# FFN first products with tokens as rows, rows scaled and turned back, and an attention norm centred in its weights

**Trace summary.** How to read it: one execution, slowest core, us unless ns; L and a number is a source line. 1 busy time by engine, 2 the same in 40 slices (tenths; PEclk the granted TensorE clock), 3 DMA queues, 4 the chain that set the end, 5 groups by cost and what they waited for, 6 DMA issues and landing times.

```text
span 606.9 us, 10623 instructions
## 1 busy us (share of the span) xinstructions
PE 579.0 (95%) x3429; PEld 498.7 (82%) x3429; DVE 529.8 (87%) x1204; ACT 405.0 (67%) x619; POOL 418.1 (69%) x393
## 2 busy tenths in 40 slices
PE   7999999999999999999999999999999999999995
PEld 6787889788897879878897888978799787987885
DVE  4689898898988989898997998989898898989797
ACT  3774666848767567766768487684876757786742
POOL 5776666777765876658668687568767596776774
PEclk9999999999999999999999999999999999999999
DMA  9103001400032000500004000240004100030001
GB/s 263 45 2 133 7 2 56 153 2 1 1 124 83 0 0 28 162 17 0 0 35 173 0 0 0 79 128 0 0 0 158 49 0 0 35 105 0 2 0 71
DMA packets 11461, 29.02 MB, mean 48 GB/s; under 512 B 2592, under 2 KB 4272, under 8 KB 11440
## 3 DMA queue, kind: packets, MB, share of 16 engines
q1 hardware_dynamic: 11408, 28.74, 14.0%
q10 hardware_dynamic: 32, 0.02, 0.0%
HBM read 20.37 MB, written 8.39 MB: 47 GB/s over the span
## 4 chain that ended last, share of the span: by engine, by line
PE 67%; DVE 11%; issue 7%; ACT 7%; POOL 6%; DMA 1%; ACTq 0%; POOLq 0%; DVEq 0%
PE bank L1525 18%; PE bank L1652 9%; PE bank L1531 9%; PE bank L1641 7%; PE bank L1663 5%; PE bank L1598 5%; PE bank L1617 3%; PE bank L1625 2%; PE bank L1608 2%; ACT fw L651 2%; DVE fw L944 2%; POOL gl L264 2%; ACT L651 2%; POOL hTl L269 2%; POOL sqs L426 1%
## 5 line engine op out<-in xcount | busy, mean ns | idle before, releaser
L264 POOL TENSOR_TENSOR gl<-fw,gh 128x512 fp32r<-128x512 f32 x80 | 102.9, 1301 | 41.5 <-DVE gh L958 33.5
L641 ACT ACTIVATE fw<-bank,b1c 128x512 f32<-128x512 f32 x96 | 62.1, 685 | 71.8 <-PE bank L1531 71.8
L426 POOL TENSOR_TENSOR sqs<-fw 128x512 f32<-128x512 f32 x48 | 62.4, 1299 | 64.7 <-ACT fw L641 64.2
L269 POOL TENSOR_TENSOR hTl<-hT,hTh 128x512 fp32r<-128x512 f32 x40 | 59.6, 1506 | 38.1 <-DVE hTh L962 36.8
L944 DVE SCALAR_TENSOR_TENSOR fw<-bank,b1c,rb 128x512 f32<-128x512 f32 x96 | 68.4, 747 | 15.7 <-ACT rb L647 15.4
L651 ACT ACTIVATE fw<-fw,vec 128x512 f32<-128x512 f32 x96 | 74.5, 808 | 10.9 <-DVE fw L944 10.4
L1652 PE MATMUL bank<-K,XN 128*128 128x256 f32 x256 | 61.5, 379 | 0.0
L401 POOL TENSOR_TENSOR rsf<-vef,neghalf 128x4 f32<-128x4 f32 x48 | 50.3, 1049 | 14.1 <-DVE vef L935 12.6
L1652 PEld LDWEIGHTS bank<-K,XN 128*128 128x128 f32 x256 | 46.8, 190 | 6.4 <-issue 0.2
L401 POOL TENSOR_TENSOR rs<-ve,neghalf 128x2 f32<-128x2 f32 (+1 forms) x48 | 40.0, 835 | 13.7 <-DVE ve L1052 6.4
L452 POOL TENSOR_TENSOR qTl<-eq,qTh 128x512 fp32r<-128x512 f32 x32 | 43.8, 1368 | 4.4 <-DVE qTh L1015 4.4
(11 more groups left out here) (170 smaller groups left out, 1703.7 us busy)
## 6 DMA issues: line engine op xcount, KB each, us to landing
X<-in_L_attn_x_dram SPq DMA_DIRECT2D x16, 512.0 KB, 6.3
RES<-in_L_attn_x_dram SPq DMA_DIRECT2D x16, 512.0 KB, 4.4
out_dram<-RES SPq DMA_DIRECT2D x14, 512.0 KB, 2.8
XNB<-in_L_ffn_qweights_dram SPq DMA_DIRECT2D x2, 512.0 KB, 7.0
out_dram<-RES SPq DMA_DIRECT2D x4, 256.0 KB, 2.0
RES<-in_L_ffn_qweights_dram SPq DMA_DIRECT2D x1, 512.0 KB, 8.7
Y<-in_L_ffn_lora_a_dram SPq DMA_DIRECT2D x4, 96.0 KB, 4.8
Wp<-in_L_attn_Wq_dram SPq DMA_DIRECT2D x1, 256.0 KB, 5.0
```

The lines of the kernel that those rows point to most:

```text
L264: engine.tensor_tensor(gl[:, h, m, :], fw[:, h, m, :], gh[:, h, m, :].bitcast(F32), ALU.subtract).then_inc(g_low[h][m], 1)
L269: engine.tensor_tensor(hTl[m][:, half(h)], hT[m][:, half(h)], hTh[m][:, half(h)].bitcast(F32), ALU.subtract).then_inc(h_low[h][m], 1)
L426: pool.tensor_tensor(sqs[:, h, :], fw[:, h, 0, :], fw[:, h, 1, :], ALU.add).then_inc(sqs_ready[h], 1)
L641: act.activation(fw[:, h, m, :], FB[h][m][:], ACT.Square, bias=b1c[:, m, j:j + 1]).then_inc(sq_ready[h], 1)
```

**Timings so far.**

| | value |
|---|---|
| time, median of 3 runs | 608.97 us (608.55 to 609.83) |
| span of the profiled execution | 606.9 us |
| busy: PE, PEld | 579.0 us (95%), 498.7 us (82%) |
| busy: DVE, ACT, POOL | 529.8 us (87%), 405.0 us (67%), 418.1 us (69%) |
| mean ns of one: square (L641), sum of squares (L426), power (L401, 128x4) | 685, 1299, 1049 |
| mean ns of one: reduction (L932), copy of the spread rstd (L647) | 697, 595 |
| mean ns of one: multiply (L944), GELU (L651) | 747, 808 |
| mean ns of one load of ScalarE's function table (L651) | 1283 |
| chain that ended last | PE 67%, DVE 11%, issue 7%, ACT 7%, POOL 6% |

**Reference program.**

```python
xn = _layernorm(x, axis=-1)
# attention branch, from xn
q = elu(split_heads(xn @ Wq + bq)) + 1.0
k = elu(split_heads(xn @ Wk + bk)) + 1.0
k = k / sqrt(sum(k * k, axis=-1) + EPS)
out = merge_heads((q @ k.T) @ split_heads(xn @ Wv + bv)) @ Wo + bo
y = xn + out
attn = (y - mean(y)) / sqrt(var(y) + EPS) * gamma + beta
# FFN branch, from xn: W_l = dequant(q_l, scale_l) + lora_b_l @ lora_a_l
h = xn
for blk in range(3):
    i0, i1 = 2 * blk, 2 * blk + 1
    y = h @ W[i0].T + biases[i0]
    y = layernorm(y) * ln_gamma[blk] + ln_beta[blk]
    y = gelu(y)
    h = (y @ W[i1].T + biases[i1]) + h
return x + attn + h
```

**Change tried.** The first products are made with tokens as rows: the data tile is the stationary operand and 256 features of the weights move, so a bank holds two tiles of 128 tokens x 256 features. VectorE adds a bias row on the way out of the bank, ScalarE squares each tile of 128 x 256 with a sum into one column, GpSimd adds epsilon and takes the power, VectorE and GpSimd each scale two of the four tiles of a half, and TensorE transposes them back for the GELU, which reads the bank. The attention's last weights and its bias are centred once, so that the mean of y is zero; ScalarE sums the squares of y in place of VectorE's statistics. The splits into high and low parts are dealt anew to VectorE, ScalarE and GpSimd, the banks get a fixed list of uses each, loads of ScalarE's function tables are placed by hand, and the orders of all engines are new. The core of the diff:

```diff
+        def normalise(engine, i, h, j, p):
+            engine.wait_ge(frstd_ready[h], nth(i, NBLK, j))
+            engine.sem_inc(rstd_seen)
+            for t in (2 * p, 2 * p + 1):
+                ins = engine.tensor_scalar(yb[:, h, t, :], yb[:, h, t, :], rsf[:, h, t:t + 1], None, ALU.mult)
+            ins.then_inc(xhat_ready[h], 1)
...
+        def q_lower(engine, i, h, m):
+            engine.wait_ge(q_high[h][m], nth(i, 1, 0))
+            engine.tensor_tensor(qTl[m][:, half(h)], eq[:, m, :], qTh[m][:, half(h)].bitcast(F32), ALU.subtract
+                                 ).then_inc(q_low[h][m], 1)
...
+        def scale_gamma(engine, i, p, at):
+            engine.wait_ge(ysq_ready, nth(i, NT, 2 * p + 1))
+            if at == HEAD:
+                engine.wait_ge(w_gamma, 16)
+            engine.tensor_tensor(Y[:, p % 2], Y[:, p % 2], gamma_r[:].unsqueeze(1).broadcast_to([P, 2, D]), ALU.mult
+                                 ).then_inc(z_ready[p], 1)
...
-            def add_squares(i, h, j):
-                pool.wait_ge(sq_ready[h], nth(i, NBLK * NC, j * NC + NC - 1))
-                pool.tensor_tensor(sqs[:, h, :], fw[:, h, 0, :], fw[:, h, 1, :], ALU.add).then_inc(sqs_ready[h], 1)
             def ffn_root(i, h, j):
+                pool.wait_ge(ybsq_ready[h], nth(i, NBLK * HT, j * HT + HT - 1))
+                pool.tensor_tensor(vef[:, h, :], msf[:, h, :], eps_ffn[:], ALU.add).then_inc(fvar_ready[h], 1)
                 pool.wait_ge(fvar_ready[h], nth(i, NBLK, j))
                 rstd(rsf[:, h, :], vef[:, h, :], HT).then_inc(frstd_ready[h], 1)
...
             def ln2_root(i, p):
+                t = slice(2 * p, 2 * p + 2)
+                pool.wait_ge(ysq_ready, nth(i, NT, 2 * p + 1))
+                pool.tensor_tensor(ve2[:, t], ms2[:, t], eps_att[:], ALU.add).then_inc(ln2_var, 1)
                 pool.wait_ge(ln2_var, nth(i, NT // 2, p))
-                rstd(rs2[:, 2 * p:2 * p + 2], ve2[:, 2 * p:2 * p + 2], 2).then_inc(ln2_rstd, 1)
+                rstd(rs2[:, t], ve2[:, t], 2).then_inc(ln2_rstd, 1)
...
-            def square(i, h, j, m, at):
+            def ffn_square(i, h, j, p):
+                act.wait_ge(yb_ready[h][p], nth(i, NBLK, j))
+                for t in (2 * p, 2 * p + 1):
+                    act.activation(gl[:, h, p, t % 2 * D:(t % 2 + 1) * D], yb[:, h, t, :], ACT.Square, scale=1.0 / DEPTH,
+                                   accum_out=msf[:, h, t:t + 1]).then_inc(ybsq_ready[h], 1)
+            def gelu(i, h, j, m, at):
+                n, count = filled(i, ("t", h, j, m), at)
+                act.wait_ge(full[n], count)
                 if at == HEAD:
-                    act.wait_ge(vecs_ready, 3)
-                    if j == NBLK - 1:
-                        act.wait_ge(shift_out, 2)
-                act.wait_ge(ffn_full[h][m], nth(i, 2 * NBLK, 2 * j))
-                act.activation(fw[:, h, m, :], FB[h][m][:], ACT.Square, bias=b1c[:, m, j:j + 1]
-                               ).then_inc(sq_ready[h], 1)
-            def rb_copy(i, h, j, at):
-                r, n = rotating(i, ("rs", h, j), at)
-                act.wait_ge(rot_full[r], n + 1)
-                act.activation(rb[:, h, :], RB[r][:], ACT.Copy).then_inc(rb_ready[h], 1)
-            def gelu(i, h, j, m):
-                act.wait_ge(yn_ready[h], nth(i, NBLK * NC, j * NC + m))
-                act.activation(fw[:, h, m, :], fw[:, h, m, :], ACT.Gelu, bias=lnb[:, m, j:j + 1],
+                    act.wait_ge(vecs_ready, 1)
+                act.activation(fw[:, h, m, :], bank[n][:], ACT.Gelu, bias=lnb[:, m, j:j + 1],
                                scale=lng[:, m, j:j + 1]).then_inc(g_ready[h], 1)
...
+            def y_square(i, p):
+                act.wait_ge(y_ready, nth(i, NT // 2, p))
+                for t in range(2):
+                    act.activation(K[:, 2 * p + t, :], Y[:, p % 2, t, :], ACT.Square, scale=1.0 / DEPTH,
+                                   accum_out=ms2[:, 2 * p + t:2 * p + t + 1]).then_inc(ysq_ready, 1)
...
-            def ffn_var(i, h, j, at):
-                r, n = rotating(i, ("var", h, j), at)
-                dve.wait_ge(rot_full[r], n + 1)
-                dve.tensor_reduce(RB[r][:, 0:HT], RB[r][:].rearrange("p (t n) -> p t n", t=HT), AX_X, ALU.add
-                                  ).then_inc(fsum_ready[h], 1)
-                dve.wait_ge(fsum_ready[h], nth(i, NBLK, j))
-                dve.tensor_scalar(vef[:, h, :], RB[r][:, 0:HT], 1.0 / D, EPS_LN, ALU.mult, ALU.add
-                                  ).then_inc(fvar_ready[h], 1)
-            def ffn_normalise(i, h, j, m, at):
+            def ffn_rows(i, h, j, p, at):
+                n, count = filled(i, ("f", h, j, p), at)
+                dve.wait_ge(full[n], count)
                 if at == HEAD:
-                    dve.wait_ge(vecs_ready, 3)
-                    if j == NBLK - 1:
-                        dve.wait_ge(shift_out, 2)
-                dve.wait_ge(rb_ready[h], nth(i, NBLK, j))
-                dve.scalar_tensor_tensor(fw[:, h, m, :], FB[h][m][:], b1c[:, m, j:j + 1], rb[:, h, :],
-                                         ALU.add, ALU.mult).then_inc(yn_ready[h], 1)
+                    dve.wait_ge(b1_ready, j + 1)
+                dve.tensor_tensor(yb[:, h, 2 * p:2 * p + 2, :], bank[n][:].rearrange("p (t d) -> p t d", t=2),
+                                  b1r[:, j, :].unsqueeze(1).broadcast_to([P, 2, D]), ALU.add
+                                  ).then_inc(yb_ready[h][p], 1)
...
             def att_y(i, p, at):
-                r, n = rotating(i, ("out", p), at)
-                dve.wait_ge(rot_full[r], n + 1)
-                dve.wait_ge(xn_based, nth(i, NT // 2, p))
+                n, count = filled(i, ("out", p), at)
+                dve.wait_ge(full[n], count)
+                dve.wait_ge(xn_based[p], nth(i, 1, 0))
+                if at == HEAD and p < 2:
+                    dve.wait_ge(full[bank_of(("w", NL - 1), HEAD)[0]], filled(0, ("w", NL - 1), HEAD)[1])
                 if p >= 2:
                     dve.wait_ge(res_ready, nth(i, NT, 2 * p - 3))
-                dve.tensor_tensor(Y[:, p % 2].rearrange("p t d -> p (t d)"), RB[r][:],
-                                  XNB[:, 2 * p:2 * p + 2, :].rearrange("p t d -> p (t d)"), ALU.add
+                elif at != HEAD:
+                    dve.wait_ge(res_ready, nth(i - 1, NT, 2 * p + 5))
+                dve.tensor_tensor(Y[:, p % 2].rearrange("p t d -> p (t d)"), bank[n][:], pair(XNB, p), ALU.add
                                   ).then_inc(y_ready, 1)
-                dve.wait_ge(y_ready, nth(i, NT // 2, p))
-                for t in range(2):
-                    dve.bn_stats(st2[:, 2 * p + t, :], Y[:, p % 2, t, :]).then_inc(ln2_stats, 1)
-                dve.wait_ge(ln2_stats, nth(i, NT, 2 * p + 1))
-                dve.sem_inc(stats_seen)
-                for t in range(2):
-                    dve.bn_aggr(mv2[:, 2 * p + t, :], st2[:, 2 * p + t, :]).then_inc(ln2_mean, 1)
-                dve.wait_ge(ln2_mean, nth(i, NT, 2 * p + 1))
-                dve.tensor_scalar(ve2[:, 2 * p:2 * p + 2], mv2[:, 2 * p:2 * p + 2, 1], EPS_ATTN, None, ALU.add
-                                  ).then_inc(ln2_var, 1)
             def att_result(i, p, at):
                 dve.wait_ge(res_loaded[p // 2], 16 * i + 16)
-                if at == HEAD:
-                    dve.wait_ge(w_row, 32)
-                for t in range(2):
-                    dve.scalar_tensor_tensor(Y[:, p % 2, t, :], Y[:, p % 2, t, :], mv2[:, 2 * p + t, 0:1], gamma_r[:],
-                                             ALU.subtract, ALU.mult).then_inc(z_ready, 1)
+                dve.wait_ge(z_ready[p], nth(i, 1, 0))
                 dve.wait_ge(ln2_rstd, nth(i, NT // 2, p))
                 for t in range(2):
                     n = 2 * p + t
-                    dve.wait_ge(z_ready, nth(i, NT, n))
                     dve.scalar_tensor_tensor(RES[:, n, :], Y[:, p % 2, t, :], rs2[:, n:n + 1], RES[:, n, :],
                                              ALU.mult, ALU.add).then_inc(res_ready, 1)
...
+            def centre_bo():
+                dve.wait_ge(w_bo, 16)
+                dve.tensor_reduce(rmean[:, NBLK, 0:1], bo_r[:], AX_X, ALU.add).then_inc(bo_step, 1)
+                dve.wait_ge(bo_step, 1)
+                dve.tensor_scalar(rmean[:, NBLK, 1:2], rmean[:, NBLK, 0:1], -1.0 / D, -1.0, ALU.mult, ALU.add
+                                  ).then_inc(bo_step, 1)
+                dve.wait_ge(bo_step, 2)
+                dve.tensor_scalar(bo_r[:], bo_r[:], rmean[:, NBLK, 1:2], None, ALU.add).then_inc(bo_ready, 1)
+            def centre_out():
+                dve.wait_ge(w_o, 16)
+                dve.tensor_reduce(omean[:, 0, :], Wos[:], AX_X, ALU.add).then_inc(wo_step, 1)
+                dve.wait_ge(wo_step, 1)
+                dve.tensor_scalar(omean[:, 1, :], omean[:, 0, :], -1.0 / D, None, ALU.mult).then_inc(wo_step, 1)
+                dve.wait_ge(wo_step, 2)
```

(232 more changed lines are left out.)

1802 lines of the change are left out of this document (897 added, 905 removed), and 48 rows, old and new, of tables (BODY_BANKS, BODY_USES, HEAD_BANKS, HEAD_USES).

**Predicted.** TensorE was taken to bound the kernel (579.0 of 606.9 us busy): 609 less 15 us of old waits and 5 us of switches gave a 589 us floor, plus 9 us of new waits at the turn, 598 us, range 586 to 614.

**After the run.** The edit cost 10.7% of the run time.

| | before | after |
|---|---|---|
| time, median | 609.08 us | 673.56 us |
| ratio, 95% interval | | 1.1065 (1.1036 to 1.1095) |
| span of the profiled execution | 606.9 us | 671.7 us |
| start to the first copy of G (ScalarE) | 66.5 us | 76.9 us |
| first to last copy of G, seven batches | 503.0 us | 557.8 us |

The change made the kernel 10.6% slower. ScalarE copies the attention's G once a batch (L677 before, L690 after), so these copies mark the batches; a batch of the kernel before took 71.6 us, not the 75 us told above. In the two traces 54.8 of the 64.8 us came up batch by batch, 10.4 us in the first batch, nothing at the end.

A forecast was written before the change was run, and what follows sets the result against it.

The forecast's parts named there:

- TensorE's matmuls cost the same: First products on TensorE: twice as many matmuls of half the width cost nothing, as weight loads stay hidden.
- six fewer switches from transposes to products: TensorE, per batch: two transpose groups per half and block become mostly one pair, 6 x 8 x 0.1 = 5 us saved.
- The old waits go, and the floor with them: TensorE's waits for rstd (8.7 us) and sum of squares (6.1 us) vanish, 14.8 us; floor 609 - 15 - 5 = 589 us.
- The new chain: Bias add to TensorE's turn: estimated 6 us after a half's last product; 0.5 us wait in two places a batch, 9 us.
- The middle block: Block 1 at the turn: TensorE has more in between than the 2.8 + 2.8 us of blocks 0 and 2.
- The rival named: Squares queue behind an exponential and table load on ScalarE; two places wait 2 us each batch, 621 us; slower overall 0.18.
- VectorE loses work: VectorE loses several us a batch, ScalarE gains as much; neither takes over as the bound.
- The head costs the same: Head, before the loop: the new bias rows cost about what the old ones did.

**Why the prediction was wrong.**

The forecast was 598 us, a gain; the kernel took 673.56 us against 609.08 us.

**Main cause.** In the new form the last link before TensorE's turn is a scaling of the rows by their rstd, half of it on GpSimd. Two passes of 128x256 take GpSimd 2.15 us (1073 ns each), VectorE 0.7 us for the same (351 ns each, where GpSimd scales nothing), and both token halves stand in GpSimd's one queue with power and scaling, 7.3 us for the two. TensorE waited 46.6 us at the turn. With GpSimd's half left out the kernel took 636.25 us, so 37 of the 64 us lost hang on it; with the same multiply as one GpSimd pass of 128x512, 650.94 us; with VectorE scaling all four tiles, 647.94 us. The other 27 us are 2 us for VectorE's half (634.13 us with no scaling at all), 10 us for squares and power (624.31 us without them too) and 15 us that stay when the whole variance chain is left out.

**TensorE's matmuls cost the same: right, within 0.5 us a batch.** It was forecast that twice as many matmuls of half the width cost nothing, and that about six fewer switches from transposes to products save 5 us. With squares, power and scaling left out, TensorE was busy 70.0 us a batch, against 69.5 us before. The extra matmuls cost at most that, and the 5 us did not show.

**The old waits go, and the floor with them: a step that failed.** The 14.8 us of waits for the sum of squares and the rstd are gone from the trace, and the forecast took the whole of it off, down to a floor of 589 us. With the variance chain left out altogether the kernel took 624.31 us, 35 us above that floor. In the loop a batch took 71.8 us against 71.6 us before. TensorE was idle for 1.8 us of it against 2.1 us before, since other short waits, all for VectorE, had come up in the new orders. The first batch was 14.5 us longer.

**The new chain: the step that failed most.** About 0.5 us of wait in two places a batch was forecast, 9 us in all, from a chain of 6 us beside 5.6 us of other work on TensorE. It was 46.6 us. Two scalings on GpSimd had been put in unmeasured, within a total, and they took 2.15 us. Even so the total held for a first half: in the batch looked at, block 0, 5.9 us from its last product to its turn (7.6 us in block 2). But TensorE had only 4.8 us of other work there, since part of the other half's product stood ahead, and waited 1.1 us. Worse, the sum took one half's chain alone. Both halves share GpSimd, and the second half's power waits for the first half's scaling. From one half's start on GpSimd to the other's are 3.4 us, where TensorE has only 1.4 us of attention work between the two turns; the second half's chain took 8.0 us, and TensorE waited 1.4 us more. The middle block, forecast free of waits, waited as well, 1.48 and 0.77 us. By the ladder of a batch: 71.8 us with no chain, 73.7 us with squares and power, 74.3 us with VectorE's scaling, 79.1 us with GpSimd's.

**The rival named was another.** It had the squares queue behind an exponential and a table load on ScalarE, 621 us. The direction was that of the outcome, the mechanism not: the squares took 405 ns each and with the power cost 1.9 us a batch.

**VectorE loses work: wrong.** Several us less a batch were forecast. Its busy time rose from 529.8 to 574.6 us, and from 64.4 to 69.4 us in one batch of the loop. ScalarE, forecast to gain what VectorE lost, went from 50.0 to 51.1 us a batch. GpSimd's stayed (418.1 and 419.5 us): the scaling filled what the sums of squares and the splits had left.

**The head costs the same: wrong.** The first copy of G came 10.4 us later. Around 53 us four short VectorE steps of the key rstd, the 1/sqrt(sum(k * k)) of attention, took 1.2 to 1.3 us each instead of 0.2 to 0.3 us, each ending just after the GpSimd pass beside it; TensorE then stood idle for 3.4 us, and its clock, 1.00 until then, was granted at 0.50 from 62 to 68 us. With two of those GpSimd passes moved away, two steps were short again, the idle time was 1.5 us, the clock stayed whole and the copy came 4.3 us earlier; about half of that was lost again in later stages, and the kernel took 671.6 us in all. The other 6 us of the head were not taken apart.

**Left open.** Leaving all of the chain out still gave 624.31 us. Its loop is 0.2 us a batch slower than before, so most of the rest lies in the head and the change into the tail, with a longer idle stretch and a longer fall of the clock in the head than the changed kernel has. Neither the attention norm nor the new orders were tried alone, so what they cost is not shown.

**What to carry to other kernels.**

Where a chain between two visits of TensorE is split over engines, sum it per engine and for all parts that share the queue, and compare that with the work in between; a chain that fits for one half may not fit for two. A wait that goes away gives time back only where nothing else comes due in its place: here 14.8 us of waits went, and without the whole chain the loop was still no faster. Before GpSimd gets a link of such a chain, take the duration of the very form from a trace: two passes with a per-partition scalar took twice as long as one pass of double width with a broadcast tensor. And a faster engine is no help at a worse place in the order: ScalarE's passes were half as long, and the kernel took 35 us more.

**What the runs showed of the hardware.**

GpSimd's time for the multiply did not follow its elements: 128x256 with a per-partition scalar took 1.04 us in the median (0.92 to 1.47), 128x512 with two tensors 1.04 us (1.04 to 1.32). VectorE took 0.35 us for the first. The Trainium skill, GPSIMD Engine Reference, section Engine selection, has elementwise operations of two inputs some 2 times slower on GpSimd than on VectorE and those of one input roughly at line rate. For this pass, one tensor and a scalar for each partition, the trace doesn't agree: the measured pass was three times as long as VectorE's.

GpSimd's passes with two tensors can hold back a VectorE operation that runs beside them. VectorE's scalings took 356 ns in the mean without GpSimd's and 444 ns with its scalar form. With its two-tensor form the mean was 642 ns: two scalings that began with a GpSimd pass of 1.04 us took 1.47 us, two that began 0.8 us into one took 0.66 us. The key rstd's steps of 0.2 to 0.3 us took up to 1.3 us and ended about 0.1 us after the GpSimd pass. The scalar form did not hold them so: in the batch looked at, two scalings on VectorE were done in 0.77 us beside two GpSimd passes that took 1.94 us. The Trainium skill, GPSIMD Engine Reference, section Specifications, says that GpSimd shares its SBUF interfaces with VectorE, with contention for VectorE instructions in a two-port mode or with two SBUF inputs. The trace agrees that the two engines hold each other up, and shows how long one such hold is; which mode an instruction ran in it does not show.
